# Mixture-of-experts block: the first three expert tiles are laid into the last step of attention, and the early tile table counts twelve batches

## The diff under test

Step 18 of attention is dropped as a step of its own, on TensorE, VectorE and ScalarE. Its operations stand between those of expert steps 0, 1 and 2. The dummy GELU that loaded ScalarE's table behind attention is gone. The early table counts the batches in front of batch 12, not 11; its matmul is issued once, and not in each turn of the loop; its operations stand behind single parts of step 16 and no longer in one block behind step 15. The eight low halves of the second weights, four behind step 16 and four behind step 17, all stand behind step 16.

```diff
-EARLY, EARLY_BATCHES = 12, 11
+EARLY, EARLY_BATCHES = 12, 12
...
-            for c in range(first + AU * turns, B + lag):
+            for c in range(first + AU * turns, B + lag - left):
                 step(0, c)
...
-        def expert_steps(eng, step, prepare=lambda part, i: None):
-
-            got = prepare("head", 0)
-            for c in range(-2, EXPERT_HEAD):
+        def expert_steps(eng, step, prepare=lambda part, i: None, begun=0, got=None):
+
+            for c in range(begun, EXPERT_HEAD):
                 step(0, c, got)
...
-        LOW_STEPS = {2: (0,), 3: (1,), 4: (2,), B: (8, 9, 10, 11), B + 1: (12, 13, 14, 15)}
+        LOW_STEPS = {2: (0,), 3: (1,), 4: (2,), B: range(E, 2 * E)}
...
-                if not isinstance(i, int):
+                if isinstance(i, int) and c == EARLY_BATCHES:
                     mm = nc.tensor.matmul(ps_early, ones_b, seen[:, par, 0, :], start=True, stop=True)
...
-            attention_steps(pe, step, 0, 3)
-
-
-            pe.wait_ge(seen_next_ok, B)
-            nc.tensor.matmul(ps_cnt, ones_b, seen[:, B % 2, 0, :], start=True, stop=True).then_inc(cnt_mm, 1)
-
+            attention_steps(pe, step, 0, 3, 1)
...
             pe.wait_ge(early, EARLY_STEPS)
-            expert_steps(pe, estep, lambda part, i: experts(pe, part, i))
+            head = experts(pe, "head", 0)
+            estep(0, 0, head)
+            estep(0, 1, head)
+            transpose_xn2(0, B - 1)
+            logits(0, B - 1)
+            estep(0, 2, head)
+            positions(0, B - 1)
+            pe.wait_ge(seen_next_ok, B)
+            nc.tensor.matmul(ps_cnt, ones_b, seen[:, B % 2, 0, :], start=True, stop=True).then_inc(cnt_mm, 1)
+            expert_steps(pe, estep, lambda part, i: experts(pe, part, i), 3, head)
...
+            early_behind = {residual: early_tiles_of_expert, ln2_stats: early_tiles_up_to, top_experts: early_table_ends,
+                            one_hot: early_table_past, row_max: early_table_experts, rows_low: early_table_done,
+                            weight_first: early_table_tiles, slot_by_expert: early_table_rows}
...
-                if isinstance(i, int) and c == B - 1:
-                    early_counts()
-
...
+                    if isinstance(i, int) and c == EARLY_BATCHES + 3 and part == slot_by_expert:
+                        early_counts()
+                    if isinstance(i, int) and c == EARLY_BATCHES + 4 and part in early_behind:
+                        early_behind[part]()
...
-                    if c == B - 1:
-                        early_table_ends()
-                        early_table_tiles()
-                        early_table_rows()
...
-                if isinstance(i, int):
+                if isinstance(i, int) and c >= 2:
                     table_part(c)
                     due_part(c)
 
-            expert_steps(dve, estep)
+            estep(0, 0, None)
+            at_end = [part for part, ahead in parts if ahead == -3]
+            routed = at_end.index(rows_low) + 1
+            for part in at_end[:routed]:
+                part(0, B - 1)
+            estep(0, 1, None)
+            for part in at_end[routed:]:
+                part(0, B - 1)
+            dve.wait_ge(cnt_mm, 1)
+
+            nc.vector.tensor_tensor(tail_i[:], ps_cnt[0:1, :], cf_sb[0:1, CF_BASE:CF_BASE + E], ALU.add).then_inc(tab, 1)
+            nc.vector.tensor_scalar(cnt_i[:], ps_cnt, float(TR - 1), None, ALU.add).then_inc(tab, 1)
+            table_part(0)
+            table_part(1)
+            expert_steps(dve, estep, begun=2)
...
-            attention_steps(act, step, 0, 3)
-            nc.scalar.activation(eg[:, 0, 0:1], eg[:, 0, 0:1], ACT.Gelu)
-
+            attention_steps(act, step, 0, 3, 1)
...
             act.wait_ge(early, EARLY_STEPS)
-            expert_steps(act, estep, lambda part, i: experts(act, part, i))
+            head = experts(act, "head", 0)
+            estep(0, 0, head)
+            normalize2(0, B - 1)
+            copy_x2T(0, B - 1)
+            estep(0, 1, head)
+            rows_high(0, B - 1)
+            gap_exp(0, B - 1)
+            rows_first_expert(0, B - 1)
+            expert_steps(act, estep, lambda part, i: experts(act, part, i), 2, head)
```

More of the change, by code:

```diff
@@ L348, in block_kernel, with attention_steps @@
         AU = 2
-        def attention_steps(eng, step, lead, lag):
+        def attention_steps(eng, step, lead, lag, left=0):
             first = lag + 2
@@ L986, in early_counts, with early_tiles_of_expert @@
                 nc.vector.tensor_copy(early_i[:], ps_early).then_inc(early, 1)
-            def early_table_ends():
+            def early_tiles_of_expert():
                 dve.wait_ge(early, 1)
@@ L991, in early_table_ends, with early_tiles_up_to @@
                                         ALU.logical_shift_right).then_inc(early, 1)
+            def early_tiles_up_to():
                 dve.wait_ge(early, 2)
@@ L995, in early_table_ends, with early_table_past @@
                                         ALU.mult).then_inc(early, 1)
+            def early_table_ends():
                 dve.wait_ge(early, 3)
                 nc.vector.tensor_reduce(early_ends[:], early_upto[:], AX.X, ALU.add).then_inc(early, 1)
-            def early_table_tiles():
+            def early_table_past():
                 tiles = cf_sb[:, CF_TILE:CF_TILE + EARLY]
@@ L1005, in early_table_tiles, with early_table_experts @@
                 nc.vector.tensor_scalar(early_capped[:], early_ends[:], float(EARLY), None, ALU.min).then_inc(early, 1)
+            def early_table_experts():
                 dve.wait_ge(early, 6)
@@ L1012, in early_table_tiles, with early_table_done @@
                                                in1=early_capped[:], op0=ALU.min, op1=ALU.subtract).then_inc(early, 1)
-            def early_table_rows():
+            def early_table_done():
                 dve.wait_ge(early, 9)
@@ L1018, in early_table_rows, with early_table_tiles @@
                 nc.vector.tensor_copy(head_experts[:], tile_expert[0:1, 0:EARLY]).then_inc(early, 1)
+            def early_table_tiles():
                 dve.wait_ge(early, 11)
@@ L1021, in early_table_rows @@
                                         ALU.subtract).then_inc(early, 1)
+            def early_table_rows():
                 dve.wait_ge(early, 14)
@@ L1077, in _ @@
             ln1_shifts(2)
[L1078 to L1084, removed]
+            attention_steps(dve, step, 0, 3, 1)
             ex, span = tile_expert[0:1, :], EXPERT_TURNS * EU
```

## What the kernel has to compute

```python
x = x + attention(layernorm(x))              # x: (16, 256, 128), causal, RoPE, one head of 128
n = layernorm(x)
w, ind = top_k(n @ Wr, 2); w = softmax(w)    # 8 experts
for e in range(8):                           # W1: (8,128,512), W2: (8,512,128)
    y_e = gelu(n @ W1[e] + b1[e]) @ W2[e] + b2[e]
x = x + sum of w[t, e] * y_e[t] over the two experts of token t
```

## Where the time went without the edit

| | |
|---|---|
| median of 3 runs | 273.62 us (271.68 to 273.75) |
| profiled execution, its own time / span | 271.33 us / 269.4 us |
| busy share TensorE / VectorE / ScalarE / GpSimd | 80% / 86% / 64% / 64% |
| 160 to 190 us: TensorE busy, clock | 29.11 of 30 us, 1.00 |
| 112 to 118 us: TensorE busy, clock | 4.34 of 6 us, 0.99 |
| 118 to 124 us: TensorE busy, clock | 2.86 of 6 us, 0.50 |
| 134.25 to 142 us: TensorE busy, clock | 5.69 of 7.75 us, 0.73 |
| early table on VectorE (15 operations) | 107.69, then 115.13 to 117.25 us |
| first up product | 135.47 to 138.0 us, first GELU from 138.35 us |

### Its profile

How to read it: one execution, slowest core, us unless ns; L and a number is a source line. 1 busy time by engine, 2 the same in 40 slices (tenths; PEclk the granted TensorE clock), 3 DMA queues, 4 the chain that set the end, 5 groups by cost and what they waited for, 6 DMA issues and landing times.

```text
span 269.4 us, 8376 instructions
## 1 busy us (share of the span) xinstructions
PE 215.7 (80%) x2139; PEld 186.8 (69%) x2140; DVE 231.0 (86%) x979; ACT 172.0 (64%) x521; POOL 173.7 (64%) x172
## 2 busy tenths in 40 slices
PE   7676986888989896835389999999999999999400
PEld 2464875777878775734268999898998989999300
DVE  3989999999999999898829999988787887886682
ACT  2224875787878787643546777686776676776530
POOL 7423166777777777657753777778777777776630
PEclk9979999999999999975579999999999999999965
DMA  7999801111111111125564425736343443339777
GB/s 200 320 363 298 243 23 41 43 42 42 40 40 51 40 40 45 36 54 102 93 173 105 99 70 104 110 84 112 85 105 89 86 103 79 89 90 335 238 218 223
DMA packets 50761, 32.02 MB, mean 119 GB/s; under 512 B 35401, under 2 KB 43986, under 8 KB 50610
## 3 DMA queue, kind: packets, MB, share of 16 engines
q1 hardware_dynamic: 41536, 20.04, 30.7%
q0 software_dynamic: 4544, 9.48, 11.1%
q10 hardware_dynamic: 4658, 2.23, 2.9%
HBM read 13.00 MB, written 14.70 MB: 103 GB/s over the span
## 4 chain that ended last, share of the span: by engine, by line
PE 45%; DVE 27%; issue 10%; DMA 7%; POOL 4%; ACT 4%; SPq 1%; POOLq 1%; ACTq 0%; DVEq 0%
PE bank L683 5%; PE bank L685 5%; PE bank L684 5%; PE bank L708 5%; PE bank L529 4%; PE bank L707 4%; PE bank L709 4%; DMA ybuf<-ys,dest 4%; POOL ybuf L1486 3%; DVE nmax L803 3%; DVE x_sb L818 3%; ACT hid L1383 2%; DMA x_sb<-x 2%; DVE rope_a L788 2%; DVE st L752 2%
## 5 line engine op out<-in xcount | busy, mean ns | idle before, releaser
L1486 POOL DMA_INDIRECT ybuf<-ys,dest x78 | 84.9, 1088 | 34.5 <-issue 22.6
L1453 POOL DMA_INDIRECT slots<-rows,slot x64 | 65.9, 1029 | 26.4 <-issue 17.9
L1383 ACT ACTIVATE hid<-bank,b1c 128x256 f32<-128x256 f32 x156 | 61.1, 476 | 32.0 <-PE bank L685 26.9
L708 PE MATMUL bank<-whl,hhl 128*128 x312 | 57.9, 220 | 0.0
L709 PE MATMUL bank<-whl,hhl 128*128 x312 | 57.7, 219 | 0.0
L707 PE MATMUL bank<-whl,hhl 128*128 x312 | 57.6, 220 | 0.0
L1194 DVE SCALAR_TENSOR_TENSOR hhl<-hid,hhl 128x1024 f16<-128x1024 f32 x39 | 47.8, 1226 | 1.3
L683 PE MATMUL bank<-xtT,whl 128*128 128x256 f16 x156 | 43.3, 277 | 3.7 <-ACT hid L1383 2.5
L1192 DVE TENSOR_SCALAR hhl<-hid 128x1024 f16<-128x1024 f32 x39 | 28.2, 723 | 17.8 <-ACT hid L1383 17.8
L684 PE MATMUL bank<-xtT,whl 128*128 128x256 f16 x156 | 43.2, 277 | 0.0
L685 PE MATMUL bank<-xtT,whl 128*128 128x256 f16 x156 | 43.1, 276 | 0.0
(11 more groups left out here) (168 smaller groups left out, 497.3 us busy)
## 6 DMA issues: line engine op xcount, KB each, us to landing
wf<-w SPq DMA_DIRECT2D x1, 2048.0 KB, 9.6
wf<-ybuf SPq DMA_DIRECT2D x4, 512.0 KB, 5.8
wf<-ybuf SPq DMA_DIRECT2D x8, 256.0 KB, 3.8
out<-x_sb ACTq DMA_DIRECT2D x8, 256.0 KB, 2.6
ybuf<-ys,dest POOLq DMA_INDIRECT x78
pads<-padt SPq DMA_DIRECT2D x1, 1064.0 KB, 9.7
slots<-pads SPq DMA_DIRECT2D x8, 133.0 KB, 3.1
slots<-rows,slot POOLq DMA_INDIRECT x64, 2.4
```

Source lines behind the costliest of these rows:

```text
L708: nc.tensor.matmul(ps, hh, lo, start=False, stop=False)
L1383: op = nc.scalar.activation(hid[:, c % 2, k, :], ps_h[c % 2][k], ACT.Gelu, bias=b1c[:, bass.ds(e, 1), k], scale=1.0 / (XS * WS))
L1453: nc.gpsimd.indirect_dma_start(slots, bass.IndirectOffsetOnAxis(slot[:, par, a, k:k + 1], 0), rows[:, par, a, :], None).then_inc(scat[par] ...
L1486: nc.gpsimd.indirect_dma_start(ybuf, bass.IndirectOffsetOnAxis(dest[:, c % EU, a:a + 1], 0), ys[:, c % 3, a, :], None).then_inc(st_y[c % E ...
```

## A guess before measuring

TensorE sets the pace from 153 us, so tile 6's start decides: a 3 us gain from interleaving becomes a load wait, starting tile 6 0.7 us later. Forecast 274.3 us, range 271.0 to 277.4 us; a clock fall would add 1 to 2.5 us.

## Measured

Run time went up by 1.2%.

| | before | changed | ratio, 95% interval |
|---|---|---|---|
| first comparison, median | 272.65 us | 275.74 us (274.89 to 277.36, 4 runs) | 1.0122 (1.0076 to 1.0169) |
| repeated, median | 273.41 us | 276.09 us (275.79 to 276.37, 4 runs) | 1.0105 (1.0047 to 1.0162) |

The changed kernel is slower by about 3 us, or 1.1 to 1.2%. The profiled execution took 276.51 us, with a span of 274.4 us. Medians are of all runs of a kernel; ratios leave out runs more than 1.5% above the fastest of the same kernel, so a ratio is not quite the quotient of two medians.

What follows compares the result with a forecast made beforehand.

Steps and rivals of the forecast that it cites:

- the likeliest case: Whole kernel: time within 1% of before, chance 0.46; faster by over 1% had 0.24, slower by over 1% 0.30.
- The front gains 7 us for the first up product: TensorE, end of attention: with step 18 gone, first up product at about 128.5 us, 7 us earlier than 135.47 us.
- The final counts come 7 us later: Batch 15's routing behind GELU 0, GELU 1 and two splits: final counts at about 141.3 us instead of 134.29 us.
- The gain becomes a wait for tile 6's load, 0.7 us net: SyncE's pads and load wait for the counts: TensorE runs dry at about 149.3 us, tile 6 starts 0.7 us later.
- Without the wait, tile 6 would start 3 us earlier: TensorE: interleaving up products 0 to 2 with the rest of batch 15, alone, puts tile 6 about 3 us earlier.
- The clock falls in that wait, 1 to 2.5 us on top: TensorE in front of tile 6: if the clock falls, as at 118 us behind similar idling, 1 to 2.5 us more.
- ScalarE pays the table load three times: ScalarE at the interleaved end: GELU, Exp, GELU each load a table, 1.28 us each, in the chain to the counts.
- The strongest way to the other side: Counts 3 us sooner than summed, or a faster load: tile 6 not late, full 3 us kept, 270.6 us.

## Afterwards

### Why the prediction was right, and where it was off

**The main cause.** The changed kernel took 275.74 us against 272.65 us before (1.0122, interval 1.0076 to 1.0169), and 276.09 against 273.41 us when repeated. It is slower because the count of all tokens per expert is ready 9 us later. SyncE waits for this count, writes eight pads (6 us), and only then loads tile 6 of the experts. TensorE, which sets the pace of the expert stage, runs dry for 2.41 us in front of tile 6, and its granted clock then falls to half for most of that tile, which costs 1.65 us more. With the loads of tiles 6 to 11 put ahead of the count and the pads, and nothing else changed, the kernel took 273.24 us beside 273.08 us for the kernel before (1.001, interval 0.9963 to 1.0057): TensorE does not wait for tile 6, its clock there stays at 1.00, and the loss is gone. In the kernel before, the same reordering changed nothing that the times can tell (1.0034, interval 0.9983 to 1.0084).

The split of the 3 us comes from single traces. In the trace with the loads ahead, the clock was also 1.00 instead of 0.50 in the work right in front of the count, which that edit does not explain; by the traces this can account for at most 1.45 of the 2.5 to 2.9 us that the median fell by.

The predicted time, 274.3 us with a range of 271.0 to 277.4 us, held the measured one. But the likeliest case was a difference within 1%, at +0.7 us, and +3.1 us came. That the range held it is due to its width, which allowed for a fallen clock. Marks below are counted from the start of VectorE's residual addition of step 14, which the change leaves alone. Point by point:

- **The front gains 7 us for the first up product.** Right. It begins at 26.74 us instead of 33.77 us, 7.03 us earlier. Step 17 starts at about the same mark, as forecast (22.14 us instead of 22.31 us): the stall behind the early count is gone, the spread table costs step 16 1.35 us (5.19 us up to the weights, 3.84 us before), and the eight weight halves take 4.95 us.
- **The final counts come 7 us later.** Right in mechanism, too small in size: 8.87 us (41.46 instead of 32.59 us). The sum left out that TensorE, idle for 2.35 us in front of batch 15's transpose while ScalarE loaded a table and computed, would do the logits, tile 2 and the down product of tile 0 at a clock of 0.50. In the kernel with the loads ahead of the counts the chain of batch 15 is the same, its trace had a clock of 1.00 there, and the counts came at 40.04 us, so this term is 1.42 us. With the first table load out of the chain too, by a dummy GELU ahead, they came at 38.82 us.
- **The gain becomes a wait for tile 6's load, 0.7 us net.** Right in mechanism; net, tile 6 started 1.95 us later. The late counts added 1.9 us to the sum, and a quicker load took back 0.7 us: from its issue to TensorE's first matmul there are 3.27 us and not 4 us, of which the chain of waits has 3.08 us to landing. The page of the kernel before already has 2.8 us as the median of these loads. So two misses in part cancelled.

```profile
153.75 0.04 issue
153.80 3.08 DMA xtT<-slots
156.88 0.19 issue
157.07 0.28 PE bank L677
```

- **Without the wait, tile 6 would start 3 us earlier.** Not in this kernel. TensorE was ready for tile 6 at 50.21 us, 0.46 us before it began in the kernel before (50.67 us). The lead of 7.03 us at the first up product was down to 0.88 us at tile 3, because TensorE's own queue holds batch 15's transpose, logits and counts in front of that tile, with waits for the other engines and half the clock. With the loads ahead of the counts, and the full clock there, tile 6 started at 48.76 us, 1.9 us earlier; a wait of 2.18 us in front of the counts' matmul is left. Only with the first table load hidden as well as the full clock was TensorE ready 2.95 us earlier (47.72 us), and there it waited 2.74 us for tile 6.
- **The clock falls in that wait, 1 to 2.5 us on top.** This was held apart from the likeliest case, and that is the step of the sum that failed. The clock fell in every trace with such a wait for tile 6, whether it lasted 2.30, 2.41, 2.74 or 3.49 us; behind the three shorter ones only when TensorE was back at work. It cost 1.65 us in the changed kernel. With it the sum is 1.95 + 1.65 = 3.6 us at the start of tile 7's up product, of which 3.2 us were left at the last up product.
- **ScalarE pays the table load three times.** It does, but two of the three cost nothing on the way to the counts. With batch 15's Exp replaced by a copy, which leaves out the exponential and with it two table loads, the counts came at the same mark (41.44 instead of 41.46 us) and the kernel took 276.42 us beside 276.09 us. The first one does matter: with it hidden in ScalarE's idle time by a dummy GELU the counts came at 38.82 us, and the kernel took 272.65 us, 0.9972 of the time before (0.9928 to 1.0015). The Trainium skill, page "ScalarE: Activation LUTs", section "What ACT_TABLE_LOAD costs", gives about 1283 ns for the load; the traces agree, with 1.28 us each.
- **The strongest way to the other side** (no lateness of tile 6, 3 us kept) needed counts 3 us earlier than summed, or a faster load; the counts came 2 us later, and the load was 0.7 us faster.

The front half by itself is harmless: with the early table and the weights moved, and the end of attention as before, the kernel took 0.9988 of the time before (0.994 to 1.0036), and every later mark in its trace stands some 0.5 us earlier. In the changed kernel's trace the interleaved end added nothing to that at tile 6: TensorE was ready for it at 50.21 us, and with the front half alone tile 6 began at 50.13 us.

What stays open: the trace with the loads ahead of the counts is 4.4 us in front of the changed kernel's at the last up product, while the medians differ by 2.5 to 2.9 us; and hiding the first table load gained 3.1 to 3.4 us, with 2.2 us in its trace, in which the wait for tile 6 and its half clock are both still there. Single traces and medians thus disagree by 1 to 2 us, so that the 3.2 us at the last up product fit the measured 3.1 us more closely than such traces can promise. Why the clock in tile 2 was 1.00 in two of the traces and 0.50 in three is not settled either.

### What to carry to other kernels

When work is interleaved to start a later stage sooner, look at what else waits for the work that is now pushed back: here the first up product gained 7 us, but TensorE had to finish the pushed-back work in front of tile 3 and kept 0.9 us of it, and the number that another queue needed for its next loads came 9 us later. A queue in program order should first issue what is already known, and only then wait for a late value: this won back the loss here, and nothing beyond it. A dummy activation that loads a table is not idle ballast: it decides whether the load lies in idle time or behind the semaphore that starts the chain.

### What the runs showed of the hardware

- The start of attention scatters: VectorE's residual of step 14, ahead of everything that the change touches on VectorE, began between 101.70 and 108.34 us in eight traces, which is more than the whole effect. The two traces with the old front have the two earliest starts (101.70 and 102.25 us), the six with the new one begin from 103.11 us on; that the new front starts it later is not shown, and the time with the front half alone, 0.9988 of the time before, speaks against a cost. Comparing marks from a common event, not from the start of the span, made the single traces agree (first up product 26.74, 26.74, 26.71, 26.76 and 26.69 us in the five kernels that have the interleaved end).
